# A pass over the graph with relation sums: order of ScalarE's copies, and VectorE's choices three groups ahead between the additions

## The diff under test

ScalarE copies the tallies of the next group before the destination one-hots of the group after it. VectorE has a function of its own for pass 2, `tiles_with_kinds`: it makes the one-hots three groups ahead instead of two, two instructions of them behind each addition, and waits for the addition only after those two. The other passes keep `tiles`, in which the branch for pass 2 falls away.

```diff
--- before.py
+++ after.py
@@ -810,10 +810,10 @@
             def rel_turn(j):
                 for s in range(4):
                     u = 4 * j + s
+                    if inside(u + 1):
+                        tally_copies(u + 1, (s + 1) % 2)
                     if inside(u + 2):
                         sel_copy(u + 2, s % 2, (s + 2) % 4)
-                    if inside(u + 1):
-                        tally_copies(u + 1, (s + 1) % 2)
             sel_copy(0, 0, 0)
             sel_copy(1, 1, 1)
             tally_copies(0, 0)
@@ -1526,21 +1526,14 @@
 
             def tiles(n, offset):
                 g0 = groups(n)
-                halves = 2 if n == 2 else 1
-                if n == 2:
-                    straight(v.memset(acc[:, :], 0.0))
-                elif n > 3:
+                halves = 1
+                if n > 3:
                     straight(v.memset(acc[:, ACCW:2 * ACCW], 0.0))
 
                 def choices(u, s):
 
                     wait(dve, sums_in_psum, g0 + u - 3)
                     choose(sel_p[s], u)
-                    if n == 2:
-                        wait(dve, tallies_in_psum, 2 * (u - 1))
-                        for c in range(4):
-                            last = v.tensor_scalar(cols(kinds[s % 2], c, EC * P), iota_h[:, :], etyc[:, bass.ds(u * 4 + c, 1)], None, ALU.is_equal)
-                        last.then_inc(kinds_ready, 1)
 
                 def turn2(j):
                     for s in range(4):
@@ -1553,10 +1546,47 @@
                         for c in range(4):
                             link(add_sum(h, c, pair[h][:, :], halves))
                         dve.sem_inc(sums_added)
-                if n == 2:
-                    dve.wait_ge(types_back, 16)
                 choices(0, 0)
                 choices(1, 1)
+                ch.run(TT // 2, turn2, 16, peel_first=True, peel_last=True)
+
+            def tiles_with_kinds(offset):
+                g0 = groups(2)
+                straight(v.memset(acc[:, :], 0.0))
+
+                def choice(u, s, c):
+                    one = v.tensor_scalar(cols(sel_p[s], c), iota, loc[:, bass.ds(u * 4 + c, 1)], None, ALU.is_equal)
+                    if c == 3:
+                        one.then_inc(sel_ready, 1)
+
+                def kind(u, s, c):
+                    one = v.tensor_scalar(cols(kinds[s % 2], c, EC * P), iota_h[:, :], etyc[:, bass.ds(u * 4 + c, 1)], None, ALU.is_equal)
+                    if c == 3:
+                        one.then_inc(kinds_ready, 1)
+
+                def turn2(j):
+                    for s in range(4):
+                        u, h, s3 = 4 * j + s, s % 2, (s + 3) % 4
+                        if h == 0:
+                            dve.load(offs, offset[0:1, bass.ds((2 * j + s // 2) * W, W)])
+                        dve.wait_ge(sums_in_psum, g0 + u + 1)
+                        for c in range(4):
+                            done = ch.step(add_sum(h, c, pair[h][:, :], 2))
+                            if inside(u + 3):
+                                if c == 2:
+                                    dve.wait_ge(tallies_in_psum, 2 * (u + 2))
+                                for k in (0, 1):
+                                    (choice if c < 2 else kind)(u + 3, s3, 2 * (c % 2) + k)
+                            ch.after(done)
+                        dve.sem_inc(sums_added)
+                dve.wait_ge(types_back, 16)
+                for u in range(3):
+                    for c in range(4):
+                        choice(u, u, c)
+                    if u == 2:
+                        dve.wait_ge(tallies_in_psum, 2)
+                    for c in range(4):
+                        kind(u, u, c)
                 ch.run(TT // 2, turn2, 16, peel_first=True, peel_last=True)
 
             def node_totals(g, offset):
@@ -1685,7 +1715,7 @@
             straight(v.tensor_tensor(norm_d[:, :], norm_d[:, :], node_sums[:, 0:P], ALU.mult))
 
 
-            tiles(2, off)
+            tiles_with_kinds(off)
             straight(v.tensor_tensor(acc[:, ACCW:2 * ACCW], acc[:, ACCW:2 * ACCW], acc[:, 0:ACCW], ALU.add))
             dve.sem_inc(acc_ready)
```

## The computation

```python
def _L1_gnn_ref(ent_emb, rel_emb, w_neighbor, w_loop, src, dst, etype):
    h = ent_emb
    for i in range(2):
        msg = (h[src] + rel_emb[etype]) @ w_neighbor[i]
        agg = jax.ops.segment_sum(msg, dst, num_segments=n) * norm
        pre = agg + h @ w_loop[i]
        h = jnp.where(pre >= 0, pre, RRELU_SLOPE * pre)
    return h
```

## Baseline

| What | Value |
|---|---|
| time, median of 3 runs | 17990.65 us (17979.29 to 17991.45) |
| the profiled execution | 17989.88 us, span 17988.1 us |
| PE busy | 10876.0 us (60%) |
| DVE busy | 10827.8 us (60%) |
| ACT busy | 2575.9 us (14%) |
| POOL busy | 12619.2 us (70%) |

### Profiler output for the unedited kernel

One profiled execution on the slowest core, in us unless ns is written; L12 is line 12 of the kernel. 1 busy time (PEld: TensorE's weight loads), 2 busy tenths in 40 slices (PEclk: granted clock), 3 DMA queues, 4 the chain that ended last, 5 costly groups with the idle time before them and its releaser, 6 DMA issues. The chain is left out here.

```text
span 17988.1 us, 257664 instructions
## 1 busy us (share of the span) xinstructions
PE 10876.0 (60%) x55629; PEld 8569.4 (48%) x55629; DVE 10827.8 (60%) x39352; ACT 2575.9 (14%) x6436; POOL 12619.2 (70%) x13124
## 2 busy tenths in 40 slices
PE   3444454888888438888777775344446777644444
PEld 1111110777777325555566665333335666633333
DVE  7767796888888777777544445444445444344444
ACT  0000000444444214444300000000000000000000
POOL 4777677677777727777777777677755777767775
PEclk7555555999999769999855555555555555555555
DMA  3111110233333211222322224222232222322224
GB/s 118 37 40 37 38 43 25 85 89 88 89 88 89 46 40 50 50 50 50 60 52 52 52 52 74 60 52 52 52 56 63 52 52 52 50 59 52 52 52 70
DMA packets 912575, 1045.38 MB, mean 58 GB/s; under 512 B 451104, under 2 KB 720296, under 8 KB 909602
## 3 DMA queue, kind: packets, MB, share of 16 engines
q0 software_dynamic: 446464, 793.91, 19.6%
q1 hardware_dynamic: 463586, 242.56, 4.8%
q10 hardware_dynamic: 2240, 6.40, 0.1%
HBM read 909.11 MB, written 132.86 MB: 58 GB/s over the span
## 5 line engine op out<-in xcount | busy, mean ns | idle before, releaser
L1525 DVE TENSOR_TENSOR acc<-acc,pair 128x128 f32 (+1 forms) x9984 | 3304.0, 331 | 4822.7 <-PE pair L973 3558.6
L973 PE MATMUL pair<-work 128*128 128x128 f32 x16640 | 3891.3, 408 | 3814.0 <-DMA work<-h_rows,idx 1673.0
L670 POOL DMA_INDIRECT work<-h_rows,idx x4992 | 4750.0, 952 | 1998.4 <-issue 1254.7
L973 PEld LDWEIGHTS pair<-work 128*128 128x128 f32 x16640 | 3368.1, 300 | 4102.1 <-issue 3476.5
L1514 DVE TENSOR_SCALAR work<-consts,loc 128x128 f32<-128x128 f32 x8320 | 1867.2, 299 | 865.1 <-DVE acc L1525 851.4
L670 POOL DMA_INDIRECT work<-l3a_rows,idx x1664 | 1576.5, 947 | 753.9 <-issue 389.8
L656 POOL DMA_INDIRECT work<-tab_p,idx x1664 | 1624.2, 976 | 676.0 <-issue 562.1
L636 POOL DMA_INDIRECT rec_d<-work,small x1568 | 1523.3, 971 | 682.5 <-issue 660.9
L670 POOL DMA_INDIRECT work<-l3b_rows,idx x1664 | 1578.2, 948 | 595.1 <-issue 389.8
L1009 PE MATMUL pair<-work,rel 128*128 128x512 bf16 x4992 | 1150.2, 380 | 0.0
L1111 PE MATMUL pair<-w1b,work 128*128 128x256 f32 x3328 | 1022.5, 389 | 164.0 <-ACT work L749 96.5
(11 more groups left out here) (257 smaller groups left out, 14043.0 us busy)
## 6 DMA issues: line engine op xcount, KB each, us to landing
work<-h_rows,idx POOLq DMA_INDIRECT x4992, 2.5
rec_d<-acc SPq DMA_DIRECT2D x8, 3762.0 KB, 44.8
acc<-rec_d SPq DMA_DIRECT2D x13, 2304.0 KB
work<-rec_d SPq DMA_DIRECT2D x208, 144.0 KB, 2.4
work<-tab_p,idx POOLq DMA_INDIRECT x1664
work<-l3a_rows,idx POOLq DMA_INDIRECT x1664, 2.6
work<-l3b_rows,idx POOLq DMA_INDIRECT x1664, 2.5
rec_d<-work,small POOLq DMA_INDIRECT x1568
```

What stands on the lines that cost most here:

```text
L670: pool.indirect_dma_start(out=ring_128[:, slot, :], out_offset=None, in_=TABLES[n][:, :], in_offset=bass.IndirectOffsetOnAxis(ap=idx[:, t: ...
L973: last = mm(pair[h][:, at + c * P:at + (c + 1) * P], ring_128[:, slot + c, :], cols(sel_p[s], c), start=True, stop=True)
L1525: return v.tensor_tensor(dst, dst, srcv, ALU.add)
```

## Timing with the edit

New time over old: 0.9966, so close to no change.

With the whole change the kernel takes 17931.89 us (median of 7 runs, 17925.38 to 17934.49), against 17991.45 us for the kernel before in the same runs: 59.6 us less, ratio 0.9966, 95% interval 0.9956 to 0.9975. Lines of the kernel after are numbered anew: destination one-hots of pass 2 are L1558 now, type one-hots L1563.

A forecast was written before the change was run, and what follows sets the result against it. GpSimd's gathers were to become pass 2's limit, saving 0.23 us x 416 groups = 95 us at most, with 17 us not won if gathers stay longer than in pass 3; predicted 17904 us, range 17882 to 17950.

The forecast's parts named there:

- a loop through VectorE's one-hots, ScalarE's copies and TensorE: Pass 2: said to hold the pass at 5.23 us a group, above GpSimd's own 5.00; TensorE idles 0.58 for tally copies.
- both halves: Pass 2: tally copies (1.92 us) right behind the tallies, and choices a turn earlier; TensorE's stall for ScalarE goes.
- TensorE's and VectorE's work fit: Pass 2: TensorE's busy 4.65 us and VectorE's 4.3 us a group fit in 5.00, so GpSimd becomes the limit.
- The rival: Pass 2: weaving stretches VectorE's turn to 5.5 us a group, 112 us more, 18103 us; chance of slower 0.05.
- the term that was mis-sized: Pass 2: gathers take 956 ns against 946 in pass 3; if that stays, 0.04 us a group or 17 us not won.
- 95 us at most: Pass 2: the most saved if GpSimd becomes the limit, 0.23 us x 416 groups.

## Afterwards

### Why the prediction was right, and where its size was off

**The limit of the pass.** The prediction took pass 2, the one with the relation sums, to be held above GpSimd's own pace of 5.00 us a group (of four gathers) by a loop through VectorE's one-hots, ScalarE's copies and TensorE: ScalarE's copy of the one-hots waited for VectorE, the copies of the tallies stood behind it, and TensorE waited for those. That was right, and it is the main cause of the 59.6 us gained. Before, TensorE was busy 4.65 us a group and idle 0.58 us for ScalarE's copies of the tallies, 5.23 together, which is the pace of the pass. With the change those 220.3 us of idle, over 2000 us of the pass, went to nothing, and GpSimd's time between its gathers fell from 352 ns a gather (1307.6 from start to start, 955.6 for the gather) to 306 (1269.2 and 963.0), 46 ns x 1664 = 76 us.

**Which half does it.** The prediction named both halves without parting them. Either is enough: with ScalarE's order alone the kernel took 17903.27 us, 78.3 less than the kernel before beside it, and with VectorE's weaving alone 17915.63 us, 65.9 less. In the second ScalarE still waited 1044.2 us for VectorE and nobody waited for ScalarE. A wait that was behind the stall is harmless once it ends early enough.

**TensorE's and VectorE's work fit.** It was said that TensorE's 4.65 us and VectorE's 4.3 us a group fit under GpSimd's 5.00. They do: TensorE now waits for gathered rows (177.1 us), and VectorE idles 1.7 us a group for relation sums. The rival, a turn of VectorE stretched to 5.5 us by the weaving, did not come; the turn takes 3.3 us.

**The length of a gather: the term that was mis-sized.** The prediction allowed 95 us at most, took off up to 17 us if gathers stayed at 956 ns in pass 2 against 946 in pass 3, and forecast 17904 us, a gain of 87, which has 8 of those 17 in it. It did not weigh that the weaving could make the gathers longer; measured were 17931.89 us, a gain of 59.6. The gathers took 963 ns. Against the kernel before that gives back 7.4 ns x 1664 = 12 us of the 76, and 64 are left in the pass; against gathers of 944 ns, those that nothing lengthens, the pass loses 19.0 ns x 1664 = 32 us, and its pace says the same (1269.2 ns from start to start against the 1250 of 5.00 us a group). That is 24 more than the forecast had in it, of the 27 us by which it was off; the last 3 are not traced.

The cause is VectorE's type one-hots (the comparisons that make the one-hots of the edge types, 128x512, f16 to bf16) beside a gather: cut to 8 columns, with as many instructions, they leave the gathers at 944 ns and the kernel at 17897.82 us, 25.3 less than the whole change beside it. With the weaving as it was changed, alone or together with ScalarE's order, the gathers are longer (962 and 963 ns) than in the kernel before (956) or with ScalarE's order alone (953). In the whole change 392 gathers beside additions and type one-hots took 1016 ns, those beside anything else 945 to 954, and 229 gathers, with a type one-hot that starts 0.40 to 0.56 us into them and another right behind it, carry 25 of the 30 us that all gathers between 6700 and 8700 us take beyond 944 ns each. VectorE's turn follows TensorE, which waits for gathered rows, so its one-hots may well come to lie at that place again and again; that this is how the weaving makes it worse is argued, not tested by itself. That the place decides is tested: with the type one-hots behind the first two additions instead of the last two, the mean gather was 947 ns and the kernel took 17894.21 us. An off-path engine had cost the limiting engine time with no semaphore between them.

**Two engines, one pair of ports.** The Trainium skill, SBUF — State Buffer, section "Who interferes with whom", has VectorE and GpSimd share one pair of SBUF ports, which `tensor_scalar` can take when it runs in a two-port mode, and which a VectorE instruction with at most one SBUF input outside those modes leaves alone. The additions, with one input in SBUF and one in PSUM, agree: gathers beside them alone took 943 ns (511, in the kernel before). In which mode the type one-hots run, no row here tells. By the same section of the Trainium skill an instruction with two SBUF inputs contends with a GpSimd instruction that reads SBUF. The run that made the type one-hots so agrees, as a gather reads its row numbers from `idx` in SBUF: 391 gathers at 1110 ns. The same section of the Trainium skill also says that the loser is blocked for the whole of the other's instruction. The traces show that now the one loses and now the other: with the whole change a gather grows by up to 195 ns, less than one type one-hot of some 345 ns, and the later the one-hot started the more, as if the gather waited for the rest of it; a one-hot that starts 0.58 to 0.62 us into a gather takes 466 ns itself, and the gather 946.

**What stays open.** What a gather does at that place is not shown, and the place is read from the whole change and the kernel with type one-hots first; in the other kernels it lies a little differently (of the one-hots of 8 columns those that start 0.45 to 0.50 us into a gather already take 401 ns instead of 224, and their gathers 944). How much of the worse figure of the two-input form is its form and how much its greater duration (413 ns against 364) was not separated. The two kernels with short gathers, 17894.21 and 17897.82 us, stood beside different runs of the kernel before, so their order says nothing.

### What to carry to other kernels

When the engine behind a stall is itself waiting for a third, move the work that needs nobody ahead of the work that waits, and see whether that alone opens the loop: here a swap of two calls was enough, and the second half of the change brought nothing more. When a pass then comes to the pace of GpSimd's gathers, compare the mean gather there with that of a pass in which it stands alone, sort the gathers by what VectorE runs beside them and by when it starts, and move VectorE's wide SBUF-to-SBUF instructions to another place in their turn; an engine with idle time can still cost the limiting one by where its instructions fall.

### What was not expected of the hardware

- An indirect gather of 128 rows took 944 ns with nothing beside it, and 1016 ns on the mean beside additions and 128x512 one-hots (f16 to bf16). With the same one-hots at another moment of it such gathers took 950 ns.
- A comparison with two SBUF inputs over 256 columns (413 ns) lengthened such gathers more than one of 512 columns with one input (364 ns): 1110 ns against 1016.
- One-hots of 8 columns (235 ns each) lengthened none: 386 gathers beside them and additions took 944 ns.
- Either side can be the one that waits: type one-hots that started 0.40 to 0.56 us into a gather kept their 345 ns while the gather grew (229 gathers, 1052 ns), and those that started 0.58 to 0.62 us into one took 466 ns while the gather kept its 946.
